# 128 bytes in front of the buffers of prologue, heads and feed-forward

## The chip, the cores and the metric

The kernel runs on one core of a Trainium2 chip. The metric is the device time of one execution in microseconds. Three runs of the kernel before gave 1942.85 to 1943.3 us, median 1943.15.

## The reference

One block of a network over 1024 tokens of width 512, all in fp32:

```python
x = x + layernorm(mamba2(layernorm(x)))
x = x + layernorm(ffn(layernorm(x)))

# mamba2: 128 heads of 64, state 128, 8 groups, chunks of 128 tokens
proj = h @ in_proj_w.T                     # 512 -> gate 8192, hBC 10240, dt 128
hBC = silu(causal_conv4(hBC)); dt = softplus(dt + dt_bias)
M = (C @ B.T) * exp(segsum(A * dt))        # per chunk and head, lower triangle
Y = M @ X + (C @ state) * exp(cumsum)      # state carried from chunk to chunk
xg = (Y + D * hs) * silu(gate)
out = (grouped_rmsnorm(xg) * norm_weight) @ out_proj_w.T    # 8192 -> 512

# ffn: 512 -> 1376 -> 512
y = (silu(x @ W_gate.T) * (x @ W_up.T)) @ W_down.T
```

## The kernel before

Large products are made in three terms. Each fp32 operand is split into a high part, rounded to the type fp32r, and a low part, the rest: ScalarE writes the high part, VectorE the low. TensorE then adds hi x hi, hi x lo and lo x hi in PSUM. `project` (L60 to L62) does so for products with xT, the transposed and normalised tokens, as moving operand and a weight tile as stationary one. `out_rows` (L68 to L70) does it for the products that give rows of tokens: there the weights (w or fw) move, and the activation (g or fg) is stationary. In the profile an instruction of TensorE is named psum<-moving,stationary.

`build` (L73) allocates the buffers that live throughout, in this order: xT_hi, xT_lo, acc, ident, tri, ones, two w_hi, two w_lo, four w_raw, two hb, rows_sb, five small ones, sums_mv, sums_st, rows_f, cpar and ln_bound. Then it runs three stages, and each allocates its own buffers behind these and gives them back at its end:

- `prologue`: normalises x, transposes it to xT, projects B, C and dt, and makes the tables of decays (pxn, pafter, pbias, palog, ..., padt, ...).
- `heads`: 8 groups (J), each of two units (q) of 8 heads' pairs. A unit projects hs and gate tiles (xT with w), transposes hs (L1462, ident with hb), and goes over 8 chunks: off-diagonal part (L1535, bcg with state), the chunk's state (L1543, xdec with bcg), sums of decays (L1468, bf16) and the diagonal part (L1524, m_t with rows_sb). After its two units a group adds its share to the output: 16 k steps of `out_rows` with w moving and g stationary, 12 matmuls each. The first 7 steps form one run, then 8 single-column products (L1577) come between, then the other 9. Buffers: hsc, gate, bcg, dts, m_t, edec, xdec, state, carried, y_off, sq_acc, g_hi, g_lo, rs, nwt.
- `ffn`: 22 tiles of gate and up weights, 24 matmuls each, with w and fw taken in turn by twos as the four weight buffers, then 22 k steps of `out_rows`, two with fw, two with w, and so on, with fg as stationary operand. Buffers: h_ff, fg_hi, fg_lo, fw_hi, fw_lo.

The allocator puts each buffer behind the one before and rounds a buffer's size up to 32 bytes per partition. The first 16384 bytes are taken by the program's DMA area and the next 128 by four constants, so xT_hi begins at byte 16512 of each partition. ln_bound ends at 121088, where the first buffer of each stage begins. Slices that TensorE reads of fp32r buffers begin at multiples of 512 bytes within them.

The order of the work is fixed by each engine's own list of instructions and by semaphores between the engines. A weight tile is loaded by SyncE's queue into w_raw, split by ScalarE (L1053, L1056, L278) and VectorE (L1063, L1067, L283), and used by TensorE. In `out_rows` g_hi is written by ScalarE (L1181, L1675) and g_lo by VectorE (L1326, L1748). Both have two buffers, so a split waits until TensorE is through with the step two before it.

Of the kernel before, what the change touches and what calls it, by code (L numbers as in the profile page):

```python
# [19 lines left out]
F32 = mybir.dt.float32  # L20
# [5 lines left out]
P = 128  # L26
# [17 lines left out]
KR = 24  # L44
KN = KR + 3 * UP
KS = P

def wait(eng, sem, value):
# [23 lines left out]
def build(nc, x, w_bcdt, w_main, w_ffn, w_down, bc_par, conv_par, norm_w, dt_bias, a_log,  # L73
          ident_c, tri_c, after_c, ones_c, rows_c, out):
    ctx = ExitStack()
    with ctx:
        def sb(name, shape, dt, stack=ctx):
            return stack.enter_context(nc.sbuf_tensor(name, shape, dt))

        bcg_dram = nc.dram_tensor("bcg_scratch", (NC, P, G, 3, P), F32, kind="Internal").ap()
        acs_dram = nc.dram_tensor("acs_scratch", (G, G, 3, 2, L), BF16, kind="Internal").ap()

        lnd_dram = nc.dram_tensor("lnd_scratch", (3, G, 2, 2, UP, L), BF16, kind="Internal").ap()
        ecs_dram = nc.dram_tensor("ecs_scratch", (G, 2, NC, 2, UP, P), F32, kind="Internal").ap()
        dts_dram = nc.dram_tensor("dts_scratch", (G, P, 2, NC, 16), F32, kind="Internal").ap()

        psum = ctx.enter_context(nc.psum_tensor("psum", [P, 8 * BANK], F32))

        def banks(b, n=1):
            return psum[:, b * BANK:(b + n) * BANK]

        xT_hi = sb("xT_hi", [P, KC, L], F32R)
        xT_lo = sb("xT_lo", [P, KC, L], F32R)
        acc = sb("acc", [P, NC, HID], F32)
        ident = sb("ident", [P, P], F32)
        tri = sb("tri", [P, P], F32)
        ones = sb("ones", [P, P], F32)  # L100
        w_hi = [sb(f"w_hi{s}", [P, KC * P], F32R) for s in range(2)]
        w_lo = [sb(f"w_lo{s}", [P, KC * P], F32R) for s in range(2)]
        w_raw = [sb(f"w_raw{s}", [P, KC * P], F32) for s in range(4)]
        hb = [sb(f"hb{s}", [P, L], F32) for s in range(2)]
        rows_sb = sb("rows_sb", [P, NC, HID], F32)
        stats = sb("stats", [P, NC, 6], F32)
        mv = sb("mv", [P, NC, 2], F32)
        rstd = sb("rstd", [P, NC], F32)
        shift = sb("shift", [P, NC], F32)
        eps_t = sb("eps_t", [P, 1], F32)  # L110
        warm = sb("warm", [P, 1], F32)

        sums_mv = sb("sums_mv", [KS, UP, L], BF16)
        sums_st = sb("sums_st", [KS, 2, L], BF16)
        rows_f = sb("rows_f", [KS, 6], F32)
        cpar = sb("cpar", [P, 2 * UP, TAPS + 2], F32)
        ln_bound = sb("ln_bound", [P, 1], F32)

        def sem(name):
            return ctx.enter_context(nc.semaphore(name))

        s_pat = sem("h_pat")
        hs_raw = [sem(f"h_raw{s}") for s in range(4)]
        hs_cpar, hs_hi, hs_lo, hs_mm = sem("h_cpar"), sem("h_hi"), sem("h_lo"), sem("h_mm")
        hs_tap, hs_taps = sem("h_tap"), [sem(f"h_taps{k}") for k in range(TAPS - 1)]
        f_raw = [sem(f"f_raw{s}") for s in range(4)]
        f_hi, f_lo = sem("f_hi"), sem("f_lo")
        f_x = [sem(f"f_x{p}") for p in range(NC // 2)]  # L130
        f_bn, f_st, f_var, f_rstd, f_shift, f_xb, f_add, f_xn = (
            sem("f_" + n) for n in ("bn", "st", "var", "rstd", "shift", "xb", "add", "xn"))
        f_rows = sem("f_rows")
        f_xt, f_xh, f_xl = sem("f_xt"), sem("f_xh"), sem("f_xl")

        args = dict(locals())
        prologue(nc, args)
        heads(nc, args)
        ffn(nc, args)
# [147 lines left out]
def prologue(nc, a):  # L287
# [8 lines left out]
    with ctx:  # L296
# [58 lines left out]
        with nc.Block() as block:  # L355
# [86 lines left out]
            def _(pool):  # L442
                pool.memset(acc[:, :, :], 0.0)

                pool.wait_ge(s_rows, 16)
                pool.tensor_copy(sums_mv[:, :, :], rows_f[:, 0:4].unsqueeze(2).to_broadcast([KS, UP, L]))\
                    .then_inc(s_pat, 1)
                pool.tensor_copy(sums_st[:, :, :], rows_f[:, 4:6].unsqueeze(2).to_broadcast([KS, 2, L]))\
                    .then_inc(s_pat, 1)
# [1438 lines left out]
```

## Time and profile before

| | |
|---|---|
| median of three runs | 1943.15 us (1942.85 to 1943.3) |
| profiled execution, its own time | 1943.68 us |
| its span in the profile | 1941.9 us |
| TensorE busy, share | 96% |
| weight loads | 79% |
| VectorE, ScalarE, GpSimd | 70%, 57%, 28% |
| DMA queues, share of 16 engines | 41.3% |
| mean granted clock of TensorE | 0.994 |

A row of the profile's groups gives line, engine, operation, buffers (written <- read, numbers left out), shape, count, then busy time in us, the mean of one in ns, and after the second bar the engine's idle time ahead of them with what ended it. A buffer's address is not part of the profile; it follows from the order of allocation in the code.

### The profile page before, as it was taken

Reading aid. Unit: us, or ns where it says so; the run is one execution under the profiler, and the core shown is the slowest. Engines: PE = TensorE matmul, PEld = TensorE weight load, DVE = VectorE, ACT = ScalarE, POOL = GpSimd, SP = SyncE. Lnnn points to the kernel's source line nnn. Section 1 sums busy time; section 2 is a strip of 40 time slices with the busy share of each in tenths; the row PEclk is TensorE's granted clock in tenths of the full one; section 3 lists DMA queues with packets and bytes.
Section 4 is the critical chain, followed back from the end, with each engine's and each line's share of the span. In section 5 each row is a group of like instructions: output and inputs, shape, how many; then the busy total and the mean of one; then the engine's idle time right before and its main releaser. Section 6 shows DMA issues by size and latency. Waiting matters only on the chain. (4 is left out here: it accounts for less than half of the span.)

```text
span 1941.9 us, 30092 instructions
## 1 busy us (share of the span) xinstructions
PE 1865.7 (96%) x10834; PEld 1537.0 (79%) x10834; DVE 1365.8 (70%) x1644; ACT 1099.7 (57%) x1368; POOL 543.8 (28%) x369
## 2 busy tenths in 40 slices
PE   6898999999999999999999999999999999989997
PEld 5677788888888888888888888888878887867886
DVE  7666679677967796779677967796779677973236
ACT  4543576467646764676467646764676467653233
POOL 1250433043304330433043304330433043300002
PEclk9999999999999999999999999999999999989999
DMA  2365534443544353435443544354435343621122
GB/s 94 97 179 154 177 103 153 121 145 101 154 120 146 100 154 121 147 100 153 120 146 102 153 121 147 102 152 120 144 103 153 120 148 100 195 77 44 45 70 82
DMA packets 238529, 240.98 MB, mean 124 GB/s; under 512 B 20609, under 2 KB 178945, under 8 KB 238401
## 3 DMA queue, kind: packets, MB, share of 16 engines
q1 hardware_dynamic: 236016, 235.28, 40.3%
q0 software_dynamic: 2384, 3.94, 0.6%
q8 instruction: 87, 1.43, 0.3%
q14 instruction: 42, 0.34, 0.1%
HBM read 221.33 MB, written 17.83 MB: 123 GB/s over the span
## 5 line engine op out<-in xcount | busy, mean ns | idle before, releaser
L60 PE MATMUL psum<-xT_hi,w_hi 128*128 128x512 f32 x1256 | 518.9, 413 | 29.0 <-DVE w_lo L1063 12.6
L62 PE MATMUL psum<-xT_hi,w_lo 128*128 128x512 f32 x1256 | 493.9, 393 | 0.0
L61 PE MATMUL psum<-xT_lo,w_hi 128*128 128x512 f32 x1256 | 492.3, 392 | 0.0
L1422 POOL TENSOR_TENSOR hsc<-hb,cpar 128x1024 f32<-128x1024 f32 x64 | 137.3, 2145 | 868.1 <-ACT hb L1152 868.1
L1266 DVE SCALAR_TENSOR_TENSOR hb<-psum,cpar,hb 128x1023 f32<-128x1023 f32 x189 | 242.2, 1282 | 133.2 <-ACT hb L1133 128.7
L60 PEld LDWEIGHTS psum<-xT_hi,w_hi 128*128 128x128 f32 x1256 | 237.7, 189 | 96.4 <-DVE hb L1266 13.8
L62 PEld LDWEIGHTS psum<-xT_hi,w_lo 128*128 128x128 f32 x1256 | 237.3, 189 | 52.5
L61 PEld LDWEIGHTS psum<-xT_lo,w_hi 128*128 128x128 f32 x1256 | 238.1, 190 | 46.6
L1235 DVE TENSOR_TENSOR m_t<-m_t,bcg 128x1024 f32<-128x1024 f32 x128 | 171.0, 1336 | 111.8 <-ACT m_t L1091 111.8
L1086 ACT ACTIVATE psum<-psum 128x1024 f32<-128x1024 f32 x128 | 129.5, 1012 | 150.4 <-PE psum L1468 150.4
L68 PE MATMUL psum<-w_hi,g_hi 128*128 128x512 f32 x512 | 205.1, 401 | 3.2 <-DVE g_lo L1326 2.4
L70 PE MATMUL psum<-w_hi,g_lo 128*128 128x512 f32 x512 | 202.1, 395 | 0.0
L69 PE MATMUL psum<-w_lo,g_hi 128*128 128x512 f32 x512 | 202.0, 394 | 0.0
L1407 POOL TENSOR_TENSOR xdec<-rows_sb,dts 128x512 f32<-128x512 f32 x112 | 143.1, 1286 | 118.5 <-PE psum L1543 112.9
L1056 ACT ACTIVATE w_hi<-w_raw,nwt 128x512 fp32r<-128x512 f32 x128 | 92.2, 720 | 131.1 <-PE psum L70 130.8
L1067 DVE SCALAR_TENSOR_TENSOR w_lo<-w_raw,nwt,w_hi 128x512 fp32r<-128x512 f32 x128 | 96.0, 750 | 93.8 <-ACT w_hi L1056 93.7
L1433 POOL TENSOR_TENSOR carried<-state,dts 128x512 f32<-128x512 f32 x96 | 138.1, 1438 | 65.9 <-DVE state L1298 65.6
L1091 ACT ACTIVATE m_t<-psum,ln_bound 128x1024 f32<-128x1024 f32 x128 | 142.6, 1114 | 10.6 <-ACT psum L1086 0.4
L1063 DVE TENSOR_TENSOR w_lo<-w_raw,w_hi 128x512 fp32r<-128x512 f32 x126 | 125.0, 992 | 28.5 <-ACT w_hi L1053 28.0
L1133 ACT ACTIVATE hb<-psum,cpar 128x1024 f32<-128x1024 f32 x63 | 75.8, 1203 | 104.0 <-PE psum L62 92.4
L1524 PEld LDWEIGHTS psum<-m_t,rows_sb 128*64 128x64 f32 x2048 | 110.5, 137 | 22.3 <-issue 20.3
L1524 PE MATMUL psum<-m_t,rows_sb 128*64 128x128 f32 x2048 | 125.9, 276 | 0.0
(169 smaller groups left out, 3042.9 us busy)
## 6 DMA issues: line engine op xcount, KB each, us to landing
w_raw<-w_main SPq DMA_DIRECT2D x256, 256.0 KB, 2.7
bcg<-bcg_scratch SPq DMA_DIRECT2D x128, 512.0 KB, 4.0
bcg<-bcg_scratch SPq DMA_DIRECT2D x128, 256.0 KB, 4.5
edec<-ecs_scratch SPq DMA_DIRECT2D x224, 128.0 KB, 4.1
w_raw<-w_ffn SPq DMA_DIRECT2D x22, 256.0 KB, 2.7
w_raw<-w_down SPq DMA_DIRECT2D x22, 256.0 KB, 2.6
w_raw<-w_bcdt SPq DMA_DIRECT2D x17, 256.0 KB, 2.9
bcg_scratch<-hb SPq DMA_DIRECT2D x8, 512.0 KB, 3.4
```

The source lines that it names most:

```text
L60: pe.matmul(out, w_hi[:, w], x_hi[:, kc, cols], start=(kc == 0), stop=False)
L61: pe.matmul(out, w_hi[:, w], x_lo[:, kc, cols], start=False, stop=False)
L62: last = pe.matmul(out, w_lo[:, w], x_hi[:, kc, cols], start=False, stop=(kc == KC - 1))
L68: pe.matmul(out, x_hi[:, rows], w_hi[:, :], start=first, stop=False)
L69: pe.matmul(out, x_hi[:, rows], w_lo[:, :], start=False, stop=False)
L70: return pe.matmul(out, x_lo[:, rows], w_hi[:, :], start=False, stop=final)
L1091: act.activation(m_t[c % 2][:, :, :], D.rearrange("p (r n) -> p r n", r=2), ACT.Exp, bias=a["ln_bound"][:, :], scale=-1.0).then_inc(s_dexp, 1)
L1235: dve.tensor_tensor(v, v, bcg[c % 2][:, :, 2, :].unsqueeze(1).to_broadcast([P, 2, UP, P]), ALU.mult).then_inc(s_m, 1)
L1266: dve.scalar_tensor_tensor(hb[i % 2][:, s:], U[i % 2][:, :L - s], cpar[:, 4 * q + i, TAPS - 1 - s:TAPS - s], hb[i % 2][:, s:], ALU.mult, A ...
L1407: pool.tensor_tensor(pairs(xdec[c % 2][:, :]), pairs(hst[:, c, :]), by_head(0, c, q), ALU.mult).then_inc(s_xdec, 1)
L1433: pool.tensor_tensor(pairs(carried[:, :]), pairs(state[c % 2][:, :]), by_head(1, c, q), ALU.mult).then_inc(s_carry, 1)
L1524: last = pe.matmul(YD[c % 2][r * HD:(r + 1) * HD, tok(i)], hst[:, c, x0:x0 + HD], m_t[c % 2][:, r, tok(i)], start=True, stop=True)
```

## The change

One more buffer of 128 bytes per partition is allocated behind ln_bound. Nothing reads or writes it. Every buffer that a stage allocates begins 128 bytes further on; the ones of `build` stay where they are.

```diff
@@ -45,6 +45,8 @@
 KN = KR + 3 * UP
 KS = P
 
+HALF_LINE = 128
+
 
 def wait(eng, sem, value):
 
@@ -116,6 +118,8 @@
         rows_f = sb("rows_f", [KS, 6], F32)
         cpar = sb("cpar", [P, 2 * UP, TAPS + 2], F32)
         ln_bound = sb("ln_bound", [P, 1], F32)
+
+        lead = sb("lead", [P, HALF_LINE // 4], F32)
 
 
         def sem(name):
```

## Rows read from the trace of the kernel before

**Rows 1.** The page's busy times, in us, with share of the span and instructions.
```profile
PE 1865.7 (96%) x10834; PEld 1537.0 (79%) x10834; DVE 1365.8 (70%) x1644; ACT 1099.7 (57%) x1368; POOL 543.8 (28%) x369
```

**Rows 2.** TensorE's groups by line and buffers; busy us, mean ns of one.
```profile
L61 PE MATMUL psum<-xT_lo,w_hi 128*128 128x512 f32 x1256 | 492.3, 392 | 0.0
...
L69 PE MATMUL psum<-w_lo,g_hi 128*128 128x512 f32 x512 | 202.0, 394 | 0.0
...
L69 PE MATMUL psum<-fw_lo,fg_hi 128*128 128x512 f32 x48 | 18.7, 390 | 0.0
```

**Rows 3.** Timeline of TensorE, down product: start us, duration us, instruction.
```profile
1892.60 0.39 PE L70 MATMUL psum<-fw_hi,fg_lo 128*128 128x512 f32 x1
...
1896.91 0.40 PE L68 MATMUL psum<-w_hi,fg_hi 128*128 128x512 f32 x1
...
1902.27 0.39 PE L70 MATMUL psum<-w_hi,fg_lo 128*128 128x512 f32 x1
```

**Rows 4.** Timeline of TensorE, up projection.
```profile
1793.03 0.39 PE L60 MATMUL psum<-xT_hi,w_hi 128*128 128x512 f32 x1
...
1803.23 0.40 PE L60 MATMUL psum<-xT_hi,fw_hi 128*128 128x512 f32 x1
...
1814.15 0.40 PE L62 MATMUL psum<-xT_hi,fw_lo 128*128 128x512 f32 x1
```

**Rows 5.** Timeline of TensorE, second run of a group's out product.
```profile
733.97 0.40 PE L69 MATMUL psum<-w_lo,g_hi 128*128 128x512 f32 x1
...
758.60 0.40 PE L70 MATMUL psum<-w_hi,g_lo 128*128 128x512 f32 x1
```

**Rows 6.** First four k steps of that product: TensorE's timeline, then busy times by stretch.
```profile
723.46 0.50 PE L68 MATMUL psum<-w_hi,g_hi 128*128 128x512 f32 x1 [0.30 <-DVE g_lo L1326]
...
711.30:723.20 11.90, 11.76 (x52) 8.88 (x48) 11.79 (x15) 10.68 (x14) 0.00 (x0) 1.00 0.22 66
```

**Rows 7.** Stretches: length; busy us of PE, PEld, DVE, ACT, POOL; granted clock, DMA share, GB/s.
```profile
733.70:758.80 25.10, 25.10 (x109) 20.39 (x110) 13.62 (x23) 10.85 (x17) 0.00 (x0) 1.00 0.30 91
1764.60:1869.20 104.60, 104.60 (x458) 85.68 (x457) 25.41 (x32) 22.39 (x32) 0.00 (x0) 1.00 0.18 53
1727.00:1760.00 33.00, 22.82 (x96) 17.17 (x95) 23.86 (x58) 18.28 (x33) 0.00 (x0) 0.84 0.13 39
```

**Rows 8.** The same view, end of the last group's out product.
```profile
1725.00:1731.00 6.00, 5.25 (x25) 3.87 (x23) 5.80 (x15) 3.51 (x7) 0.00 (x0) 1.00 0.18 46
```

**Rows 9.** Timeline of ScalarE and TensorE, second half of the down product.
```profile
1905.49 0.63 ACT L278 ACTIVATE fw_hi<-w_raw 128x512 fp32r<-128x512 f32 x1 [1.58 <-PE psum L70]
...
1919.62 0.39 PE L69 MATMUL psum<-fw_lo,fg_hi 128*128 128x512 f32 x1
...
1921.01 0.39 PE L69 MATMUL psum<-fw_lo,fg_hi 128*128 128x512 f32 x1
```

**Rows 10.** Timeline of TensorE, products of 128 columns in a unit.
```profile
775.97 1.03 PE L1462 MATMUL psum<-ident,hb 128*128 128x128 f32 x8
...
812.51 1.97 PE L1524 MATMUL psum<-m_t,rows_sb 128*64 128x128 f32 x32
```

**Rows 11.** Groups of VectorE: low parts of g and of fw.
```profile
L1326 DVE TENSOR_TENSOR g_lo<-hsc,g_hi 128x512 fp32r<-128x512 f32 x128 | 87.6, 685 | 3.5 <-ACT g_hi L1181 3.5
...
L283 DVE TENSOR_TENSOR fw_lo<-w_raw,fw_hi 128x512 fp32r<-128x512 f32 x22 | 15.1, 692 | 48.3 <-ACT fw_hi L278 48.3
```

**Rows 12.** bcg: an issue, the times to landing from 800 to 822, its reader.
```profile
807.19 0.37 SPq L982 DMA_DIRECT2D bcg<-bcg_scratch  x1
...
DMA to landing us min/median/max: 3.5/3.9/4.3
...
814.41 1.05 PE L1535 MATMUL psum<-bcg,state 128*128 128x128 f32 x7
```

**Rows 13.** Timeline of TensorE at the start of the feed-forward.
```profile
1739.86 0.63 PE L61 MATMUL psum<-xT_lo,w_hi 128*128 128x512 f32 x1
...
1742.42 0.63 PE L61 MATMUL psum<-xT_lo,w_hi 128*128 128x512 f32 x1
```

## What the change was forecast to do to the time

> **What bounds the kernel now.** I read the page's head first. TensorE is busy for 1865.7 of the 1941.9 us of the span, VectorE for 70% of it [rows 1]. So the end is set by the start-to-start time of TensorE's matmuls and by its few waits. The change adds no instruction, removes none and leaves every wait. It can only act through what one instruction takes at another address. 
>
> The kernel before already holds both cases. With both operands of the fp32r products at one remainder, a middle product (L61, L69) lasts 390 ns (fw with fg) or 392 (xT with w, where runs are short and many start after something else), with different ones 394 (w with g) [rows 2]. Durations are modelled, so I took start-to-start times from the timeline. In the down product two k steps read fw and the next two read w, with the same fg and the same work beside them: fw/fg from 1892.60 to 1896.91 is 19 starts, 226.8 ns each; w/fg from 1896.91 to 1902.27 is 23, 233.0 ns each [rows 3]. In the up projection the buffers change places: xT/w from 1793.03 to 1803.23 is 45, 226.7 ns; xT/fw from 1803.23 to 1814.15 is 47, 232.3 ns [rows 4]. So both 128/128 and 0/0 give 226.7, and 128/0 gives 232.3 to 233.0. The heads' out product, w/g, is a 128/0 pair: from 733.97 to 758.60 is 106, 232.4 ns [rows 5]. That gives **5.7 ns for one mixed fp32r matmul** (6.3 in the down product).
>
> The Trainium skill speaks against such a price. "TensorE: Matmul & The Clock Gate", Part 2: What happens when you issue a matmul, has TensorE read SBUF through two independent ports, one for the streamed operand and one for the weight load, so that the two could not meet. By that rule the sum below would be 0; the alternation at fixed surroundings in [rows 3] goes against it, and the case that no address matters is kept as a rival.
>
> **The change, part by part.**
>
> *Heads, out product.* 1536 matmuls (3 x 512), 192 in each of 8 groups. In each group the first four k steps (48) don't count: TensorE waits twice for g_lo there, the second time 0.30 us before 723.46, and VectorE is full (11.79 of 11.90 us) [rows 6], so the 48 x 5.7 = 0.27 us that TensorE gains become waiting. What is late next is VectorE's own chain. The other 144 are 36 behind this wait and 108 in the second run, which has TensorE full (25.10 of 25.10 us busy, [rows 7]). 144 x 5.7 = 0.82 us a group, less two such starts: after a wait even an aligned run needs some six matmuls to settle, about 0.03 us in all: the start at 1921.01 is six after 1919.62, 1.39 us, where 6 x 226.7 is 1.36 [rows 9]. 0.77 x 8 = 6.2 us. Of the last group the final 26 matmuls only bring forward a wait for the normalisation, with VectorE busy 5.80 of 6.00 us [rows 8]: minus 0.15. So 6.05.
>
> *Up projection.* xT/fw, 240 matmuls. The first 24 lie before a wait (TensorE is busy for only 22.82 of 33 us there), so 0. The other 216 lie in 1764.6 to 1869.2, where TensorE is busy for 104.60 of 104.60 us [rows 7]: 216 x 5.7 = 1.25, and the resettling at each change from fw back to w, a few ns each, also goes. I take 1.3.
>
> *Down product.* w/fg, 120 matmuls at 6.3 = 0.76 us. TensorE waits twice for fg_lo near the end, the second time before 1919.62. The chain in front of these waits begins with ScalarE at 1905.49, which itself waited for a TensorE product [rows 9], so the waits move with TensorE and only the 24 mixed matmuls inside the chain (0.15) are lost: 0.61. The starts from w back to fw, which also need resettling today, add a little: 0.65.
>
> *The other matmuls.* xT/w, ident/hb and the bf16 sums keep their relation. bcg/state and xdec/bcg go from 0/0 to 128/128, and nothing above tells these apart. m_t/rows_sb (2048 records) goes from mixed to equal. 32 records of it take 1.97 us, and they run two at a time: 0.123 a pair, ends included. Eight of ident/hb, equal today, take 1.03 us: 0.129 each, ends included [rows 10]. So no price is seen. Nearest bound above: a quarter of 5.7 for 128 columns, 1.4 ns x 1024 pairs = 1.5 us; below 0. I take 0.
>
> *Other engines.* g_lo (inputs at 0/0) costs VectorE 685 ns, fw_lo (128/0) 692 [rows 11]. If the 7 ns more were a price of mixed inputs, instructions with one input on each side would gain them and g_lo would stay. VectorE's chain counts only in the stretches named above, some ten instructions in each: below 0.1 us a group, 0.8 in all as a gain, 0 taken.
>
> *Transfers.* bcg, edec, dts and the rest now land 128 bytes off. SyncE issues bcg at 807.19, it lands within 4.3 us, by 811.5, and its first reader starts at 814.41 [rows 12]: 2.9 us to spare. So 0, and a transfer would have to last 1.7 times as long to be seen; from there each microsecond more is paid in up to 96 chunks. The Trainium skill, "DMA: Bandwidth & Descriptors", How a descriptor splits into AXI transactions, says that a descriptor must fetch from the 256-byte boundary below its start. For a run of 512 bytes that would be 20 beats in place of 16, an estimate of a quarter more; with the landing times above that is 1.1 us and stays covered. No row here isolates it.
>
> *The clock.* Between heads and feed-forward the granted clock was 0.84 over 33 us [rows 7], which is 0.16 x 33 / 0.5 = 10.6 us at the lower level, 1.2 GHz, around TensorE's waits there, and the six starts from 1739.86 to 1742.42 are 427 ns apart [rows 13]. Everything there now comes 6 us earlier. If the lower level then covers more or fewer matmuls, each is 200 ns; I allow eight either way, 1.6 us, and take 0.
>
> **Sum.** 6.05 + 1.3 + 0.65 = 8.0 us off the profiled execution's own 1943.7 (span 1941.9 and 1.8 around it). That execution lies 0.5 above the median, 1943.15, so **1935.2 us**. If nothing is absorbed, 1536 x 5.7 + 240 x 5.7 + 120 x 6.3 = 10.9 us, and with m_t's 1.5 and the clock's 1.6 at most 14. Short runs of xT/w start some 130 times in the heads; at 0.03 us each for settling, a pattern that falls out otherwise could give or take half of 3.9 us, 2.
>
> **What the trace can't decide.** By 512, xT and w leave 128, and g, fg and fw leave 256. So equal pairs are equal by 512 too, and the mixed pairs differ by 128. After the change the first group stays at 128 and the second goes to 384: equal by 256, apart by 256 by 512. Slices begin at multiples of 512 within the buffers, so a period above 512 would have shown among the equal pairs. No fp32r pair of today has that distance. Everything hangs on whether the pattern repeats after 256 bytes or after 512.
>
> **Rivals.**
> 1. *The period is 512 and a distance of 256 costs what 128 does.* For: the numbers above fit it as well. Against: nothing. The 1896 mixed matmuls stay at 232 to 233 ns and the time at 1943.2.
> 2. *The period is 512 and the price grows with the distance* (0 ns at 0, 5.7 at 128, so 11.4 at 256). All mixed matmuls go to 238 ns. 1896 x 5.7 = 10.8 us more, less what the waits for g_lo take in (2.2) and the tails (0.5): 1951.3 us. It is slower beyond what can be measured from 2.6 ns above today's price (3.9 us over 1500 matmuls). For: one step of 128 did cost. Against: nothing shows a growth.
> 3. *Only part arrives*: the period is 256, but faster matmuls meet starts and waits worse, and 2 to 3.5 us remain: 1940.4.
> 4. *No address matters*: the 5.7 ns belong to something else that goes with w beside fg and with fw beside xT, nothing changes, and the time stays at 1943.2. For: the work of the other engines is never quite the same in two stretches. Against: w and fw change places between [rows 3] and [rows 4], and the price goes with the pairing. The ports rule of the Trainium skill's TensorE page, cited above, is this rival's mechanism.
>
> **Chances.** Forecast 0.64, rival 1 0.12, rival 2 0.12, rival 3 0.07, rival 4 0.05. The likeliest case's own range is 1931.5 to 1938. With rivals 1 and 4 the range goes to 1943.7. 0.2% is 3.9 us, about what a measurement of this kernel can tell. Faster by more: 0.64 and a little of rival 3, 0.66. Slower: 0.12 and a remainder for transfers, 0.13. Within: 0.21.
>
> **What would show it.** In the profile after: the mean of L69 and L70 over w and g at 390 ns in place of 394 and 395; w/fg runs with 226.7 between starts like fw/fg; the out product's second half (108 matmuls) in 24.5 us in place of 25.1; each group of heads 0.77 us shorter; the waits for g_lo 0.27 longer; VectorE, ScalarE and transfers unchanged. Wrong: starts of w/g at 232 (rival 1) or 238 (rival 2), or a first wait for bcg.

## The result, and the profile after

The changed kernel takes 1935.81 us, median of six runs (1934.65 to 1938.0), beside 1943.61 (1942.85 to 1945.57, six runs) for the kernel before on the same chip. The ratio is 0.9961, with a 95% interval of 0.9951 to 0.9971. The profiled execution took 1935.87 us with a span of 1934.0. The forecast was 1935.2.

The page's busy times, its main DMA queue (packets, MB, share of 16 engines) and two groups of issues (count, KB each, median us from issue to landing), kernel after:

```profile
PE 1855.7 (96%) x10834; PEld 1536.3 (79%) x10834; DVE 1366.0 (71%) x1644; ACT 1099.5 (57%) x1368; POOL 543.7 (28%) x369
...
q1 hardware_dynamic: 236016, 235.28, 42.4%
...
bcg<-bcg_scratch SPq DMA_DIRECT2D x128, 512.0 KB, 4.2
bcg<-bcg_scratch SPq DMA_DIRECT2D x128, 256.0 KB, 4.9
```

Two of these lines in the kernel before:

```profile
q1 hardware_dynamic: 236016, 235.28, 40.3%
...
bcg<-bcg_scratch SPq DMA_DIRECT2D x128, 256.0 KB, 4.5
```

TensorE's busy time falls by 10.0 us [rows 1] and the span by 7.9. The other engines stay where they were. The transfers of the same bytes keep the DMA engines busy for longer.

TensorE's groups by line and buffers, kernel after. Its lines from 60 on stand 2 further down, those behind the new buffer 4:

```profile
L71 PE MATMUL psum<-w_lo,g_hi 128*128 128x512 f32 x512 | 199.4, 390 | 0.0
...
L71 PE MATMUL psum<-fw_lo,fg_hi 128*128 128x512 f32 x48 | 18.7, 389 | 0.0
```

w/g goes from 394 ns to 390 [rows 2]. These durations are modelled; the time between starts is the better measure. The timeline of TensorE, kernel after (start us, duration us, instruction): first and last matmul of the second run of a group's out product, then the ends of a stretch of the up projection, then three starts of the down product.

```profile
731.57 0.40 PE L71 MATMUL psum<-w_lo,g_hi 128*128 128x512 f32 x1
...
755.64 0.39 PE L72 MATMUL psum<-w_hi,g_lo 128*128 128x512 f32 x1
...
1797.15 0.39 PE L63 MATMUL psum<-xT_lo,fw_hi 128*128 128x512 f32 x1
...
1807.58 0.39 PE L64 MATMUL psum<-xT_hi,fw_lo 128*128 128x512 f32 x1
...
1878.52 0.39 PE L70 MATMUL psum<-w_hi,fg_hi 128*128 128x512 f32 x1
...
1883.96 0.39 PE L70 MATMUL psum<-fw_hi,fg_hi 128*128 128x512 f32 x1
...
1889.40 0.39 PE L70 MATMUL psum<-w_hi,fg_hi 128*128 128x512 f32 x1
```

The out product's 106 starts take 24.07 us, 227.1 ns each, where they took 24.63 [rows 5]. xT/fw takes 10.43 us for 46, 226.7 ns, in place of 232.3 [rows 4]. In the down product the 24 starts of w/fg and the 24 of fw/fg behind them now both take 5.44 us, 226.7 ns; before they were 233.0 and 226.8 [rows 3]. These pairs now leave 128 and 384 by 512 and are as fast as pairs that are equal by 512. So the open question, 256 or 512, is answered: the pattern repeats after 256 bytes. (The addresses count all the small buffers between rows_sb and sums_mv, which are six: stats, mv, rstd, shift, eps_t and warm.)

A whole group of heads, from the first matmul of its out product to that of the next, comes from these two rows, six groups apart:

```profile
516.01 0.50 PE L70 MATMUL psum<-w_hi,g_hi 128*128 128x512 f32 x1
...
1675.15 0.50 PE L70 MATMUL psum<-w_hi,g_hi 128*128 128x512 f32 x1
```

That is 193.19 us a group. The same two starts in the kernel before:

```profile
517.24 0.50 PE L68 MATMUL psum<-w_hi,g_hi 128*128 128x512 f32 x1
...
1682.08 0.50 PE L68 MATMUL psum<-w_hi,g_hi 128*128 128x512 f32 x1
```

That is 194.14 a group. The saving is 0.95 us a group, where 0.77 was forecast. I call this length the group's period; in kernels whose operands stand alike it agrees to some 0.03 us (194.11 to 194.16 in the four kernels whose heads' operands stand to each other as before, 193.16 to 193.19 in the three that moved all of the heads' buffers), and it carries most of the experiments, since whole executions of one kernel scatter by several us.

### The profile page after: what moved, and what is told of

Read it like the earlier page. It is cut to its first block and busy times, and to the rows that moved or that the text cites. A ratio compares the mean times of both kernels' runs of the same rounds, so it can differ in the third digit from the quotient of the medians.

```text
span 1934.0 us, 30092 instructions
## 1 busy us (share of the span) xinstructions
PE 1855.7 (96%) x10834; PEld 1536.3 (79%) x10834; DVE 1366.0 (71%) x1644; ACT 1099.5 (57%) x1368; POOL 543.7 (28%) x369
## 3 DMA queue, kind: packets, MB, share of 16 engines
q1 hardware_dynamic: 236016, 235.28, 42.4%
## 5 line engine op out<-in xcount | busy, mean ns | idle before, releaser
L70 PE MATMUL psum<-w_hi,g_hi 128*128 128x512 f32 x512 | 203.1, 397 | 4.7 <-DVE g_lo L1330 4.7
```

Of the source, the lines that this page charges most:

```text
L70: pe.matmul(out, x_hi[:, rows], w_hi[:, :], start=first, stop=False)
```

## The experiments

The theory: a fp32r matmul of 512 columns starts 226.7 ns after the last when moving and stationary operand leave the same remainder by 256, and some 6 ns later when they don't. Main rival at this point: the extra 128 bytes help through something else that goes with the place of the buffers. Each diff is against the kernel before; every `lead` is allocated and never used. "Distance" is the stationary operand's remainder less the moving one's, by 256; before, w/g is at 128, xT/fw and w/fg too.

### One stage at a time: e1_heads_only, e2_ffn_only

```diff
+        lead_h = sb("lead_h", [P, 128 // 4], F32)      # e1
         hsc = sb("hsc", [P, 2 * UP, L], F32)
...
+        lead_f = sb("lead_f", [P, 128 // 4], F32)      # e2, before h_ff
```

> 128 bytes in front of the heads' buffers alone; prologue and feed-forward stay as before. If the price belongs to the pair of operands: w with g starts every 226.7 ns, xT with fw and w with fg stay at 232.3 and 233.0, and the kernel is 7.1 us faster than before (what the changed kernel had gained by the end of the heads), ratio 0.9963. If the gain came from a shift of everything or from less contention elsewhere: between 0 and 7.1 us, and the feed-forward would change too.

> 128 bytes in front of the feed-forward's buffers alone. Pair theory: w with g stays at 232.4 ns, xT with fw and w with fg go to 226.7; 1.95 us less than before if the clock is granted as before (ratio 0.9990), and 0.5 us less if another stretch at the lower level falls on matmuls near 1753 us, as in the changed kernel's profile. If the missing 1.5 us of the feed-forward has another cause, such as a longer wait, the stage from its first xT with w to its end shortens by no more than 0.4 us at the same granted clock.

Measured: heads alone 1936.87 us (ratio 0.9963, 0.9951 to 0.9976), feed-forward alone 1941.54 (0.9990, 0.9981 to 0.9999), beside 1943.55. Period 193.16 and 194.16. TensorE's timeline with heads alone:

```profile
730.80 0.40 PE L69 MATMUL psum<-w_lo,g_hi 128*128 128x512 f32 x1
...
754.88 0.39 PE L70 MATMUL psum<-w_hi,g_lo 128*128 128x512 f32 x1
...
1797.64 0.40 PE L61 MATMUL psum<-xT_lo,fw_hi 128*128 128x512 f32 x1
...
1808.33 0.40 PE L62 MATMUL psum<-xT_hi,fw_lo 128*128 128x512 f32 x1
```

And with the feed-forward alone:

```profile
733.58 0.39 PE L69 MATMUL psum<-w_lo,g_hi 128*128 128x512 f32 x1
...
758.21 0.40 PE L70 MATMUL psum<-w_hi,g_lo 128*128 128x512 f32 x1
...
1802.73 0.39 PE L61 MATMUL psum<-xT_lo,fw_hi 128*128 128x512 f32 x1
...
1813.15 0.39 PE L62 MATMUL psum<-xT_hi,fw_lo 128*128 128x512 f32 x1
```

Heads alone: w/g 24.08 us for 106, 227.2 ns, and xT/fw 10.69 for 46, 232.4. The feed-forward alone: w/g 24.63, 232.4 ns, and xT/fw 10.42, 226.5. Each run is fast exactly where its own buffers were moved. The prologue's part of the change does nothing that could be seen.

### The distance alone, and everything moved together: e3_lead_256, e6_ahead_of_all

e3 puts 256 bytes where the change puts 128 (in front of each of the three stages). e6 puts 128 bytes in front of xT_hi, so every buffer moves and no distance changes.

```diff
+        lead_p = sb("lead_p", [P, 256 // 4], F32)      # e3, before pxn
+        lead_h = sb("lead_h", [P, 256 // 4], F32)      # e3, before hsc
+        lead_f = sb("lead_f", [P, 256 // 4], F32)      # e3, before h_ff
...
+        lead_x = sb("lead_x", [P, 128 // 4], F32)      # e6, before xT_hi
```

> 256 bytes in place of 128 in front of all three stages' buffers, so g, fg and fw leave 0 by 256 again while every address still moves. Pair theory with a period of 256: all as before, 232.4 ns for w with g, time within 0.5 us of before. If what counts is that the buffers moved, or which further buffers they meet: 226.7 ns and 7 to 8 us less.

> 128 bytes in front of xT_hi, so that every buffer moves by 128: xT, w, rows_sb to 0 and g, fg, fw to 128 by 256. The distance stays 128. Pair theory: as before, 232.4 ns, ratio 1.000. If it mattered on which side the operand of the out product lies by itself (g at 128): 226.7 ns and 0.996.

Measured: e3 1943.82 us, ratio 1.0004 (0.9994 to 1.0013), period 194.11. e6 1943.37, ratio 0.9999 (0.9990 to 1.0008), period 194.11. The out product's second run in e3:

```profile
733.25 0.39 PE L69 MATMUL psum<-w_lo,g_hi 128*128 128x512 f32 x1
...
757.88 0.40 PE L70 MATMUL psum<-w_hi,g_lo 128*128 128x512 f32 x1
```

And in e6:

```profile
731.54 0.40 PE L69 MATMUL psum<-w_lo,g_hi 128*128 128x512 f32 x1
...
756.17 0.40 PE L70 MATMUL psum<-w_hi,g_lo 128*128 128x512 f32 x1
```

Both take 24.63 us, 232.4 ns each, exactly as before. An addition of 256 does nothing, which shows the period from the other side. In e6 every address is 128 off and nothing is gained, so what counts is how the two operands stand to each other.

### Only the operand of the out product: e5_g_only, e9_not_g

e5 moves g_hi, g_lo and what lies behind them; bcg, state, xdec, m_t stay. e9 is the complement: 128 bytes in front of hsc and another 128 in front of g_hi, so everything of heads moves to 128 but g, which comes back to 0.

```diff
+        lead_h = sb("lead_h", [P, 128 // 4], F32)      # e9 only
         hsc = sb("hsc", [P, 2 * UP, L], F32)
...
         sq_acc = sb("sq_acc", [P, L], F32)
+        lead_g = sb("lead_g", [P, 128 // 4], F32)      # e5 and e9
         g_hi = [sb(f"g_hi{s}", [P, BANK], F32R) for s in range(2)]
```

> 128 bytes in front of g_hi and g_lo of the heads alone; hsc, bcg, m_t, state, xdec stay at 0 and the feed-forward as before. Pair theory: the heads' gain is all in w with g, so each group takes 193.2 us as with all the heads' buffers moved (before: 194.1), ratio 0.9963. Rival: the 0.18 us a group above the forecast came from m_t with rows_sb or from VectorE's inputs; then a group takes 193.4 and the ratio is 0.997.

> 128 bytes in front of the heads' buffers and 128 more in front of g_hi, so that hsc, bcg, m_t, state, xdec go to 128 by 256 while g_hi and g_lo stay at 0. With all the heads' buffers moved a group took 193.19 us, with g alone 193.34, before 194.14. If the missing 0.15 us is the load of a stationary operand (state) while xT still moves: a group takes 193.99 us, and each step from xT with w to bcg with state takes 228 ns in place of 233. If it is chance of how waits fall: 194.14 and 233.

Measured: e5 1937.59 us (ratio 0.9971, 0.9959 to 0.9982), period 193.34, w/g 227.1 ns. TensorE's timeline of e5:

```profile
730.46 0.39 PE L69 MATMUL psum<-w_lo,g_hi 128*128 128x512 f32 x1
...
754.53 0.39 PE L70 MATMUL psum<-w_hi,g_lo 128*128 128x512 f32 x1
```

e9, one profiled run at 1946.51, has a period of 193.94, with w/g at 24.63 us for 106, as before:

```profile
734.88 0.39 PE L69 MATMUL psum<-w_lo,g_hi 128*128 128x512 f32 x1
...
759.51 0.40 PE L70 MATMUL psum<-w_hi,g_lo 128*128 128x512 f32 x1
```

So g alone brings 0.80 us a group and the other buffers of heads 0.20; together 1.00, beside 0.98 for all of heads (e1) and 0.95 in the changed kernel. The 0.20 belong to something that the forecast priced at nothing. The starts of six groups, added up by pairs of neighbouring instructions, say where most of it is. Ten times a group TensorE goes from an xT/w matmul to a bcg/state product. This too is a moving operand of 128 streaming while a stationary one, state, is loaded from 0. Of these 60 passages 54 go on without a wait: 233.2 to 233.3 ns on average before and in e5 (state at 0), 228.3 to 228.4 in the changed kernel, in e1 and in e9 (state at 128). The other six take longer, mostly 378 ns before and 326 after. In sum 2.478 us a group before, 2.381 after, and 2.374 in e9: 0.10. One of these passages in the kernel before, with its times rounded to 10 ns:

```profile
797.91 0.40 PE L62 MATMUL psum<-xT_hi,w_lo 128*128 128x512 f32 x1
798.15 1.06 PE L1535 MATMUL psum<-bcg,state 128*128 128x128 f32 x8
```

The same passage in the kernel after:

```profile
794.91 0.39 PE L64 MATMUL psum<-xT_hi,w_lo 128*128 128x512 f32 x1
795.14 0.27 PE L1539 MATMUL psum<-bcg,state 128*128 128x128 f32 x1
```

The bcg/state products among themselves and the xT/w runs give 0.04 each. e9's whole time is no argument against this: TensorE's clock was at its lower level in six stretches before the first group's product, where the kernel before has three. Over the whole span it was granted 0.989 against 0.994. The period leaves those stretches out.

### What a distance costs: e4_sweep_32_64, e7_sweep_96_160, e8_sweep_192_224

Each has one size in front of hsc (it sets w/g) and another in front of h_ff (it sets xT/fw and w/fg). The sizes are in the names.

```diff
+        lead_h = sb("lead_h", [P, 32 // 4], F32)       # e4; 96 in e7, 192 in e8
         hsc = sb("hsc", [P, 2 * UP, L], F32)
...
+        lead_f = sb("lead_f", [P, 64 // 4], F32)       # e4; 160 in e7, 224 in e8
         h_ff = sb("h_ff", [P, FT, L], F32)
```

> Other distances: 32 bytes in front of the heads' buffers, 64 in front of the feed-forward's. The stationary operand then lies 160 (heads) and 192 (feed-forward) bytes behind the moving one by 256. If any distance but 0 costs the same: 232.4 and 232.3. If the price follows how far apart the two are around a circle of 256: 128 is worst, so 230.9 at 160 (96 away) and 229.5 at 192 (64 away). A value below 226.7 would say that 0 is not the best distance.

> 96 bytes in front of the heads' buffers, 160 in front of the feed-forward's: the stationary operand lies 224 (32 before the moving one) and 32 behind it by 256. At 192 the last sweep gave 229.0 to 229.6, at 160 233.3, at 128 232.4. If the price grows with the distance around a circle of 256: about 228 for both. If direction matters: one of the two near 226.7 or below, the other near 230 or above.

> 192 bytes in front of the heads' buffers, 224 in front of the feed-forward's: the stationary operand lies 64 (heads) and 96 (feed-forward) behind the moving one by 256. Circle: 229.3 at 64 and 233.3 at 96, as at 192 and 160. If direction matters, other values; any below 226.7 would make a faster kernel.

Measured, in ns between starts, from one profiled execution of each; w/g over 106 starts of one run, xT/fw over 46, w/fg over a run in the down product:

| distance | w/g | xT/fw | w/fg | from |
|---|---|---|---|---|
| 0 | 227.1 | 226.7 | 226.7 | changed kernel |
| 32 | | 233.3 | 233.4 | e7 |
| 64 | 233.3 | | | e8 |
| 96 | | 234.3 | 234.1 | e8 |
| 128 | 232.4 | 232.3 | 233.0 | before |
| 160 | 233.3 | | | e4 |
| 192 | | 229.0 | 229.6 | e4 |
| 224 | 233.4 | | | e7 |

Distance 64 and the one distance with a smaller price, 192, in the timelines. First e8:

```profile
730.23 0.39 PE L69 MATMUL psum<-w_lo,g_hi 128*128 128x512 f32 x1
...
754.96 0.39 PE L70 MATMUL psum<-w_hi,g_lo 128*128 128x512 f32 x1
```

And e4:

```profile
1806.14 0.39 PE L61 MATMUL psum<-xT_lo,fw_hi 128*128 128x512 f32 x1
...
1816.67 0.39 PE L62 MATMUL psum<-xT_hi,fw_lo 128*128 128x512 f32 x1
```

The 106 starts of e8 take 24.73 us, 233.3 ns; e4's 46 take 10.53, 228.9. The idea that price grows with the distance around a circle of 256 bytes, highest at 128 and small at 32 and 224, falls: 32 costs more than 128. Of eight distances only 0 is free, and 192 costs some two fifths. The table isn't complete for each pair, and 192 was measured only in the feed-forward. The whole times, one execution each, were 1945.63 us (e4), 1945.79 (e7) and 1941.53 (e8); they lie within the scatter of single executions and rank nothing. In the same three kernels fw and fg, which stay equal to each other, begin at 64, 160 and 224 by 256. Their runs settle to 226.7 ns as well, after up to ten longer steps.

### Load or stream: e10_g_lo_apart

Of the three terms hi x hi, lo x hi and hi x lo, two use g_hi and one g_lo. TensorE loads the next stationary operand while the present matmul streams: in the kernel before, the weight load for the L69 matmul that starts at 744.43 starts at 744.20, together with the L68 matmul ahead of it. e10 puts g_hi at distance 0 and g_lo at 128.

```diff
+        lead_g = sb("lead_g", [P, 128 // 4], F32)
         g_hi = [sb(f"g_hi{s}", [P, BANK], F32R) for s in range(2)]
+        lead_l = sb("lead_l", [P, 128 // 4], F32)
         g_lo = [sb(f"g_lo{s}", [P, BANK], F32R) for s in range(2)]
```

> g_hi at 128 by 256, g_lo at 0. The order of stationary operands is g_hi, g_hi, g_lo. If the next product's load of its stationary operand meets the running product's moving operand, the step L69 to L70 is the long one (while L69 runs, g_lo is loaded): about 5.7 to 10 ns more there, the other two near 227, mean 229 to 230. If a product's own two operands meet: L70 to L68 is the long one. If each change of distance unsettles the stream: all three steps above 230.

Measured: 1943.57 us in one run, period 193.93. A stretch of its timeline in the middle of a run:

```profile
744.74 0.40 PE L69 MATMUL psum<-w_lo,g_hi 128*128 128x512 f32 x1
744.97 0.40 PE L70 MATMUL psum<-w_hi,g_lo 128*128 128x512 f32 x1
745.21 0.39 PE L68 MATMUL psum<-w_hi,g_hi 128*128 128x512 f32 x1
745.43 0.40 PE L69 MATMUL psum<-w_lo,g_hi 128*128 128x512 f32 x1
```

Over that run's 106 steps the means are 226.9 ns from L68 to L69, 232.3 from L69 to L70 and 234.1 from L70 to L68. L69's own two operands are equal; what is unequal beside it is w_lo streaming while g_lo is loaded. That this step is long speaks for the stream and the load of the next stationary operand getting in each other's way. It agrees with the passages above, where too the price fell on the step before the product with state. A third place agrees: after the first seven k steps w/g is followed by the single-column products, whose stationary operand is sq_acc. In e5 w and g are both at 128 and sq_acc at 0, and this step takes 233.3 ns on average over the eight groups; in the changed kernel, with all three at 128, it takes 228.3. But the step from L70 to L68 is long as well, although g_hi, loaded there, is equal to the stream. In e9 the step from the last w/g (w at 128, g at 0) to xT/w, whose stationary operand is equal to the stream, is long too: 232.6 ns, where the changed kernel has 226.7. Either the matmul's own pair counts too, or one delayed load takes more than one step to catch up. The runs don't separate these, and it stays open.

### Below 32 bytes: e11_fine_16_8

Slices of g begin 16 bytes further on, in a buffer of its own size plus 256 bytes; fg and fw 8 bytes. With leads of 128 the distances are 16 and 8.

```diff
+        lead_h = sb("lead_h", [P, 128 // 4], F32)
...
+        g_hi = [sb(f"g_hi{s}", [P, BANK + 64], F32R)[:, 4:BANK + 4] for s in range(2)]
+        g_lo = [sb(f"g_lo{s}", [P, BANK + 64], F32R)[:, 4:BANK + 4] for s in range(2)]
...
+        lead_f = sb("lead_f", [P, 128 // 4], F32)
...
+        g_hi = [sb(f"fg_hi{s}", [P, BANK + 64], F32R)[:, 2:BANK + 2] for s in range(2)]
...
+        fw_hi = [sb(f"fw_hi{s}", [P, KC * P + 64], F32R)[:, 2:KC * P + 2] for s in range(2)]
```

> Small distances: g_hi and g_lo of the heads 16 bytes behind the remainder of w, fg and fw 8 bytes behind that of w and xT (slices that begin 4 or 2 elements into wider buffers). At 32 the price was as high as at 128 (233.3). If only exact equality is free: 232 or more at 16 and at 8. If the operands have to share a piece of 16 or 32 bytes: 226.7 at 8, and at 16 226.7 as well if the piece is larger than 16.

Measured: 1943.36 us in one run, period 193.87. Four stretches of its timeline:

```profile
723.49 0.39 PE L69 MATMUL psum<-w_lo,g_hi 128*128 128x512 f32 x1
...
731.20 0.39 PE L70 MATMUL psum<-w_hi,g_lo 128*128 128x512 f32 x1
...
733.44 0.40 PE L69 MATMUL psum<-w_lo,g_hi 128*128 128x512 f32 x1
...
758.17 0.39 PE L70 MATMUL psum<-w_hi,g_lo 128*128 128x512 f32 x1
...
1879.81 0.39 PE L68 MATMUL psum<-fw_hi,fg_hi 128*128 128x512 f32 x1
...
1885.40 0.39 PE L68 MATMUL psum<-w_hi,fg_hi 128*128 128x512 f32 x1
...
1890.94 0.40 PE L68 MATMUL psum<-fw_hi,fg_hi 128*128 128x512 f32 x1
```

At distance 16 the second run takes 24.73 us for 106, 233.3 ns. Yet the same buffers gave 7.71 us for the 34 starts from 723.49 on, 226.8 ns. This run begins behind the wait for g_lo, and it kept the free pattern to its end. It did so in five of the eight groups; in the other three the same run, behind the same wait, took 233.3 to 233.4 ns. So the wait alone doesn't decide it. At this distance the price isn't a fixed sum per matmul; it is a rhythm into which a run can fall or not. At distance 8, w/fg takes 5.54 us for 24, 230.8 ns. And fw/fg, both at 136 by 256 and so at distance 0, takes 5.59 for 24, 232.9 ns, where it was 226.7. That is one of two runs at 233; the other three of the five take 231. An equal remainder isn't enough there. Among the pairs tried, those that are always free are equal by 256 and begin at a multiple of 32.

### The bf16 sums too: e12_sums_too

Here the 128 bytes stand in front of sums_mv, so sums_mv and sums_st move as well.

```diff
+        lead = sb("lead", [P, 128 // 4], F32)
         sums_mv = sb("sums_mv", [KS, UP, L], BF16)
```

> The 128 bytes in front of sums_mv in place of behind ln_bound: the bf16 operands sums_mv and sums_st go to 128 by 256 too, all others as in the changed kernel. If passages between bf16 and fp32 products pay for different remainders: each of the 96 and more passages 5 ns less, 0.5 to 1 us below the changed kernel, ratio to before 0.9955 to 0.996. If not: as the changed kernel, 0.9961, group 193.19 us.

Measured: 1934.39 us (1933.59 to 1936.02, five runs), ratio 0.9950 (0.9936 to 0.9963). Its period, 193.19, is that of the changed kernel, and its span is 1934.2 beside 1934.0. The second run of a group's out product takes 24.07 us (731.78 to 755.85), the same as there. The intervals overlap (up to 0.9963 and from 0.9951), and no row shows a gain of its own. I read it as no gain: the same kernel measured again. No version beat the changed one beyond what can be measured.

## Why the forecast came out right, and where it missed, point by point

**The period (the open question).** Forecast 256 with chance 0.64, on no row that could decide it; in that it was a guess that came true. Right, by the changed kernel and by e3. Rival 1 (no change at 512) and rival 2 (slower) fall with it, and rival 3 (1940.4 us) falls by the time. Rival 4 falls by e1 and e2: moving one operand by 128 bytes took 5.3 ns off each w/g matmul. The Trainium skill's "TensorE: Matmul & The Clock Gate", Part 2: What happens when you issue a matmul, gives stream and weight load a port each, so that a load takes no bandwidth from the running matmul. The measurement goes against this and decides: the time of a matmul here does depend on how the places of the two operands stand to each other.

**5.7 ns a matmul, 144 of 192 in a group, 0.77 us.** The out product's 192 intervals shrank from 45.285 to 44.532 us a group: 0.75. Right. It is made up a little differently. The two waits for g_lo grew by 0.19 us in sum, not by 0.27. They read in the kernel after:

```profile
715.12 0.50 PE L70 MATMUL psum<-w_hi,g_hi 128*128 128x512 f32 x1 [0.19 <-DVE g_lo L1330]
...
721.25 0.50 PE L70 MATMUL psum<-w_hi,g_hi 128*128 128x512 f32 x1 [0.39 <-DVE g_lo L1330]
```

The second wait is 0.39 where it was 0.30 [rows 6], the first 0.19 where the gap was 0.09. So more of the first four steps' gain got through, and a bit more was lost to settling (227.1 on average, 226.7 once steady).

**Heads, 6.05 us.** Measured 7.2: from the first group's first matmul of the out product to the first of xT/fw, 1416.6 us after and in e1, 1423.8 before. This is the step that was mis-sized, and the term is the one that the forecast put at 0: "bcg/state and xdec/bcg go from 0/0 to 128/128, and nothing above tells these apart." I looked at the operands of one product. The stationary one is loaded while another product streams, and ten times a group that is xT at 128. Of stream and loaded operand the passages were mixed pairs, and they gave 0.10 us a group by the starts; with what goes along, 0.15 to 0.20 by e5 and e9. Seven groups' passages lie in this stretch and make 1.1 to 1.4 us; the first group's lie ahead of it.

**Last group's minus 0.15.** From its first matmul to the first of xT/fw the kernel after is 0.6 us shorter, where 0.62 was forecast. Right.

**m_t/rows_sb: 0, bound 1.5 us.** Right. It went from mixed to equal, and the steps between these products take 13.56 us a group before and after. All that isn't named above comes to 0.02 us a group.

**Feed-forward, 1.3 + 0.65 us.** In the profile of the kernel after it brought only 0.3: from the first xT/fw to the end 194.64 us, before 194.96. The down product did as forecast (0.7). What went missing is in the up projection, and it is the clock. A window of the kernel after (length; busy us of PE, PEld, DVE, ACT, POOL; granted clock, DMA share, GB/s), then the two matmuls at the ends of six in the slow stretch:

```profile
1752.00:1758.00 6.00, 6.00 (x21) 4.76 (x20) 1.98 (x3) 2.05 (x4) 0.00 (x0) 0.72 0.01 3
```

```profile
1753.55 0.63 PE L63 MATMUL psum<-xT_lo,w_hi 128*128 128x512 f32 x1
...
1756.11 0.62 PE L63 MATMUL psum<-xT_lo,w_hi 128*128 128x512 f32 x1
```

The granted clock is 0.72 from 1752 to 1758, that is the lower level for 0.28 x 6.0 / 0.5 = 3.4 us. The six steps from 1753.55 to 1756.11 are 427 ns each, with TensorE busy for 6.00 of 6.00 us. TensorE had stood still for 2.34 us, waiting for xT_lo, until 1751.65. The kernel before has the same wait, 2.34 us until 1759.08, and at this point of the program it ran at full clock:

```profile
1759.00:1765.50 6.50, 6.42 (x28) 5.28 (x29) 2.53 (x5) 3.01 (x6) 0.00 (x0) 1.00 0.11 31
```

Some eight matmuls at 200 ns more are about 1.5 us, inside the 1.6 that the forecast allowed either way. Nothing ties it to the change: e3 and e6, where nothing is gained, have such a stretch too. In e2, where it is absent, the feed-forward takes 192.9 us, 2.1 less than before: 1.4 in the up projection and 0.7 in the down product. With the feed-forward's buffers as before it takes 195.0 us with no second stretch (the kernel before), 195.7 and 196.8 with one as long as above (e5, e6), 197.3 with twice that (e1, e3, e9, e10). So two errors cancelled, which was luck: heads gave 1.2 us more, and the clock took 1.5. Without the clock's share the profile says 7.2 + 2.1 = 9.3 us. e1 and e2 add up to 0.37% and 0.10%, 9.1 us, and e12 measured 9.1. The median of the changed kernel says 7.8. All of these lie within each other's uncertainty (the changed kernel's interval is 5.6 to 9.5 us); I read some 8 to 9 us from them.

**VectorE: 0, below 0.8.** Right. g_lo lasts 686 ns after, 685 before; fw_lo, whose inputs became equal, 691 after 692 [rows 11]. The 7 ns between the two aren't a price of mixed inputs.

**Transfers unchanged: wrong, though it cost nothing.** The median landing of bcg's 256 KB issues went from 4.5 to 4.9 us, of its 512 KB issues from 4.0 to 4.2, that of edec's from 4.1 to 4.4, and q1's share from 40.3% to 42.4% with the same packets and bytes. It goes with the place of these buffers of the heads, bcg, edec and their neighbours, which no run moves apart: in the kernels where they begin at 0 by 256 (before, e2, e3, e5, e10) the share is 39.9 to 40.5%, in the nine others 41.8 to 42.4%. In e5 the 256 KB issues land in 4.5 us, as before.

The Trainium skill, "DMA: Bandwidth & Descriptors", How a descriptor splits into AXI transactions, says that a descriptor that does not start on a 256-byte boundary costs more beats. The trace agrees in direction, with the written side moved off that boundary. The estimate of a quarter from 20 beats in place of 16 was too large. The landing of the 256 KB issues grew by a tenth, the share of busy time by 2.1 of 40.3, a twentieth, and the single packets of 512 bytes on q1 took 27.9 ns on average between 300 and 1700 us of the trace, where they took 27.2. The 2.9 us to spare ahead of bcg's reader [rows 12] covered it.

## What to carry to other kernels

Where TensorE is full with fp32r products of 512 columns that each load a stationary operand, work out the start of each moving and each stationary buffer by 256 and make them equal, at multiples of 32; a filler of 128 bytes took 0.4% off this kernel. Compare each stationary operand with the stream that runs while it is loaded, which at a change of product is the previous product's moving operand, and with its own stream too, since e10 leaves open whether that counts. Judge such a change by the length of a repeated stretch in the trace (194.14 to 193.19 us), since whole executions of one kernel scatter by several us: those of the kernel before took from 1940.2 to 1946.9.

## What the runs showed of the hardware

- Only distance 0 of eight multiples of 32 is free; its nearest neighbours, 32 and 224, cost more than 128 does (233.3 and 233.4 ns beside 232.4), and 192 some two fifths (229.0).
- At distance 16 one and the same pair of buffers ran at 233.3 ns in most runs and at 226.8 in others, and the same run of the program did either, from group to group.
- Two operands that are equal by 256 but lie 8 bytes off the 32-byte grid ran at 231 to 233 ns in place of 226.7.
- Between two kernels with the same feed-forward, the number of matmuls that fell on the lower clock level behind the heads differed enough to move the end by up to 2.3 us.
